# Last phase with hid and the maxima in PSUM, moments taken in layer 1, powers in bulk, and the rounding constant from a two-bit mask and a ScalarE pass

**Profiler page.** One profiled execution on the slowest core, in us unless ns is written; L12 is line 12 of the kernel. 1 busy time (PEld: TensorE's weight loads), 2 busy tenths in 40 slices (PEclk: granted clock), 3 DMA queues, 4 the chain that ended last, 5 costly groups with the idle time before them and its releaser, 6 DMA issues. The chain is left out here.

```text
span 1783.8 us, 45975 instructions
## 1 busy us (share of the span) xinstructions
PE 1379.6 (77%) x11754; PEld 966.6 (54%) x11755; DVE 1399.2 (78%) x4640; ACT 750.2 (42%) x1837; POOL 1149.0 (64%) x1257
## 2 busy tenths in 40 slices
PE   2998888888862859999962878787877886776776
PEld 1665555555541547888851545454544544554554
DVE  5688888888866459888874777777777776999997
ACT  1555555554531125555531444444443444333332
POOL 2037777777776743444427777777777742888884
PEclk9999999898975979999985777768887788789788
DMA  5432222222213746777752222222222210000000
GB/s 178 116 130 70 68 66 65 66 68 65 66 51 84 213 117 198 213 219 216 215 159 56 64 65 65 63 65 63 66 63 65 64 48 2 12 15 15 18 15 21
DMA packets 218820, 155.53 MB, mean 87 GB/s; under 512 B 93954, under 2 KB 201860, under 8 KB 217860
## 3 DMA queue, kind: packets, MB, share of 16 engines
q0 software_dynamic: 31744, 65.08, 12.4%
q1 hardware_dynamic: 113268, 44.61, 9.3%
q10 hardware_dynamic: 73744, 45.09, 8.7%
HBM read 87.55 MB, written 67.11 MB: 87 GB/s over the span
## 5 line engine op out<-in xcount | busy, mean ns | idle before, releaser
L383 POOL DMA_INDIRECT rows<-rows_out,slot x384 | 370.8, 966 | 132.9 <-issue 125.9
L371 POOL DMA_INDIRECT rows_in<-to_send,slot x324 | 315.0, 972 | 96.5 <-issue 92.3
L463 PEld LDWEIGHTS pt_ps<-const_sb,probs 128*128 128x128 f32 x1024 | 116.5, 149 | 226.4 <-issue 221.8
L675 DVE SCALAR_TENSOR_TENSOR x_all<-rows,weights,x_all 128x128 f32 (+1 forms) x384 | 133.5, 348 | 125.0 <-DMA rows<-rows_out,slot 122.2
L463 PE MATMUL pt_ps<-const_sb,probs 128*128 128x128 f32 x1024 | 177.6, 300 | 67.1 <-ACT probs_t L598 66.1
L1268 POOL DMA_DIRECT2D xin<-rows_in x224 | 120.6, 538 | 161.5 <-issue 151.5
L628 ACT ACTIVATE probs<-score_ps 128x512 f32<-128x512 f32 x256 | 142.7, 595 | 111.7 <-PE score_ps L440 108.4
L869 DVE TENSOR_REDUCE neg_max<-score_ps 128x8 bf16<-128x512 f32 x256 | 169.5, 684 | 24.7 <-PE score_ps L430 23.3
L504 PE MATMUL b_ps<-v_sb,probs_t 128*64 128x18 f32 x4096 | 170.5, 217 | 6.4 <-ACT probs_t L618 0.2
L430 PE MATMUL score_ps<-k_sb,q_sb 64*64 64x512 f32 x1024 | 173.2, 754 | 0.0
L504 PEld LDWEIGHTS b_ps<-v_sb,probs_t 128*64 128x64 f32 x4096 | 145.7, 143 | 39.5 <-issue 23.2
(11 more groups left out here) (239 smaller groups left out, 3274.6 us busy)
## 6 DMA issues: line engine op xcount, KB each, us to landing
rows_out<-yout ACTq DMA_DIRECT2D x112, 256.0 KB, 2.7
cx<-in_ctx SPq DMA_DIRECT2D x256, 64.0 KB
xin<-rows_in SPq DMA_DIRECT2D x224, 64.0 KB, 2.0
xin<-rows_in POOLq DMA_DIRECT2D x224, 64.0 KB, 2.8
rows<-rows_out,slot POOLq DMA_INDIRECT x384
rows_in<-to_send,slot POOLq DMA_INDIRECT x324, 2.2
x_all<-in_x SPq DMA_DIRECT2D x4, 1024.0 KB, 10.2
rows_in<-zeros ACTq DMA_DIRECT2D x4, 1024.0 KB, 5.7
```

Source lines behind the costliest of these rows:

```text
L371: pool.indirect_dma_start(M["rows_in"][:, :], bass.IndirectOffsetOnAxis(ap=slot[:, s.k % 4, j:j + 1], axis=0), to_send[:, s.k % 4, :], Non ...
L383: pool.indirect_dma_start(rows[:, s.k % 2, j, :], None, M["rows_out"][:, :], bass.IndirectOffsetOnAxis(ap=slot4[:, s.k % 4, j:j + 1], axis ...
L463: mm = pe.transpose(pt_ps[:, c, :], probs[:, (s.k - 1) % 2, (4 * r + c) * P:(4 * r + c + 1) * P], ident)
L675: v.scalar_tensor_tensor(out=xt, in0=rows[:, b, n - 1, :], scalar=at_tile(M["weights"], t)[:, n - 1:n], in1=xt, op0=ALU.mult, op1=ALU.add) ...
```

**Old kernel.**

- time, median of three runs (range): 1787.65 us (1785.76 to 1793.82)
- profiled execution, its span: 1785.96 us, 1783.8 us
- busy over the span: PE, VectorE, ScalarE, GpSimd: 1379.6, 1399.2, 750.2, 1149.0 us
- 1200 to 1300 us (attention of layer 1): PE, VectorE, ScalarE, GpSimd busy: 78.4, 75.2, 41.8, 75.0 us
- 1580 to 1740 us (last phase): VectorE busy, GpSimd busy: 160.0, 138.8 us

**Reference program.**

```python
def fp4_quant_dequant(x):                      # blocks of 16 along the last dim
    xb = x.reshape(shape[:-1] + (shape[-1] // BLOCK, BLOCK))
    scale = jnp.max(jnp.abs(xb), axis=-1, keepdims=True) / 6.0
    scale = jnp.maximum(scale, jnp.float32(1e-12))
    xn = xb / scale
    idx = jnp.searchsorted(_MID, jnp.abs(xn))  # grid 0 .5 1 1.5 2 3 4 6
    q = _GRID[idx] * jnp.sign(xn) * scale
    return q.reshape(shape)
...
x = x + jnp.tanh(g_xattn[1]) * _L1_xattn_ref(_layernorm(x), ctx_1024, Wq, bq, Wk, bk, Wv, bv)
gate = fp4_linear(_layernorm(x), w_gate)       # 128 -> 352, inputs and weights rounded
y = fp4_linear(_layernorm(x), w_up)
h = silu(gate) * y
x = x + jnp.tanh(g_ffn[1]) * fp4_linear(h, w_down)   # h rounded too, 352 -> 128
```

**Patch.** The attention phase of layer 1 takes the moments of each finished tile into mv1 and has one more step; the powers for three quarters of the tiles are one GpSimd operation in its last steps, those of the rest one operation at the start of the last phase. In the last phase the product of silu and the other half is written back to PSUM, the block maxima go to PSUM, h and x share one array for scale and reciprocal, and the rounding constant comes from a mask of two bits and a ScalarE pass in place of an exponent mask and a VectorE pass. The lags of x go down by one, h's final product and the sum stand in different steps, and the phase has 40 steps in place of 39.

```diff
+REST = 3 * T // 4
+
+
+def first_moments(v, M, lo, hi):
+
+    return v.tensor_scalar(M["var0"][:, lo:hi, :], M["mv1"][:, lo:hi, 1:2], EPS, None, ALU.add)
+
+
+def first_shifts(v, M, lo, hi):
+
+    return v.scalar_tensor_tensor(out=M["mean0"][:, lo:hi, :], in0=M["mv1"][:, lo:hi, 0:1], scalar=-1.0,
+                                  in1=M["rstd0"][:, lo:hi, :], op0=ALU.mult, op1=ALU.mult)
+
+
 def attention_phase(nc, M, layer):
 
 
...
+                if s.const and s.s == T + ln_lag + 2:
+                    pool.wait_ge(M["var_done"], 1)
+                    nc.gpsimd.tensor_tensor(M["rstd0"][:, 0:REST, :], M["var0"][:, 0:REST, :],
+                                            M["minus_half"][:, 0:1].unsqueeze(1).to_broadcast([P, REST, 1]),
+                                            ALU.pow).then_inc(M["rstd_done"], 1)
...
+            def moments_out(s):
+
+                b = s.k % 2
+                if lag(s, z + 4):
+                    t = s.back(z + 4)
+                    dve.wait_ge(added.sem, added.count(s.back(1), 2))
+                    apart()
+                    v.bn_stats(stats_out[:, b, :], at_tile(x_all, t)).then_inc(moments.sem, 1)
+                    dve.wait_ge(moments.sem, moments.count(s, 1))
+                    apart()
+                    v.bn_aggr(mv_out[:, b, :], stats_out[:, b, :]).then_inc(moments.sem, 1)
+                    dve.wait_ge(moments.sem, moments.count(s, 2))
+                    v.tensor_copy(at_tile(M["mv1"], t), mv_out[:, b, :]).then_inc(moments.sem, 1)
+                if s.const and s.s == T:
+                    dve.wait_ge(moments.sem, moments.count(s.back(1)))
+                    first_moments(v, M, 0, REST).then_inc(M["var_done"], 1)
+                if s.const and s.s == LAST:
+                    dve.wait_ge(M["rstd_done"], 1)
+                    first_shifts(v, M, 0, REST).then_inc(M["shift_done"], 1)
+                    dve.wait_ge(moments.sem, moments.count(s))
+
...
                 routing(s, 2)
+                if layer == 1:
+                    moments_out(s)
                 add_up(s, 1)
...
+TOP_BITS = 0x40800000
+STEP_ONE = 1.25 * 2.0 ** 22
...
+        hid = u_ps[:, :, 0:F]
+        amax = u_ps[:, 0, F:F + HB + XB]
+
...
+                if lag(s, 4):
+                    pool.wait_ge(h_sum.sem, h_sum.count(s))
+                    nc.gpsimd.tensor_tensor(h_blocks(q, b ^ 1), h_blocks(q, b ^ 1), h_blocks(c, b ^ 1), ALU.subtract)\
+                        .then_inc(h_end.sem, 1)
+                    pool.wait_ge(h_end.sem, h_end.count(s, 1))
+                    pool.wait_ge(ht.sem, ht.count(s.back(1)))
+                    nc.gpsimd.tensor_tensor(in_blocks(hq[:, b, :, :]), h_blocks(q, b ^ 1), each(scale, b ^ 1, 0, HB),
+                                            ALU.mult).then_inc(h_end.sem, 1)
                 if lag(s, 0):
-                    pool.wait_ge(ln.sem, ln.count(s))
-                    nc.gpsimd.tensor_tensor(rstd[:, b, :, :], var_eps[:, b, :, :],
-                                            M["minus_half"][:, 0:1].unsqueeze(1).to_broadcast([P, 2, 1]),
-                                            ALU.pow).then_inc(rs.sem, 1)
-                for a in x_arrays(s):
+                    pool.wait_ge(magic_x.sem, magic_x.count(s))
+                    nc.gpsimd.tensor_tensor(x_blocks(q, b), x_blocks(t, b), x_blocks(c, b), ALU.add)\
+                        .then_inc(x_end.sem, 1)
+                    pool.wait_ge(x_end.sem, x_end.count(s, 1))
+                    nc.gpsimd.tensor_tensor(x_blocks(q, b), x_blocks(q, b), x_blocks(c, b), ALU.subtract)\
+                        .then_inc(x_end.sem, 1)
+                    pool.wait_ge(x_end.sem, x_end.count(s, 2))
                     pool.wait_ge(xt.sem, xt.count(s.back(1)))
-                    round_off(nc.gpsimd, pool, a)
-                for a in h_arrays(s):
-                    pool.wait_ge(ht.sem, ht.count(s.back(1)))
-                    pool.wait_ge(a.sem, a.count(7))
-                    nc.gpsimd.tensor_tensor(a.r, a.r, a.c, ALU.subtract).then_inc(a.end.sem, 1)
-                    pool.wait_ge(a.end.sem, a.end.count(s, 1))
-                    nc.gpsimd.tensor_tensor(a.out, a.r, a.each_scale, ALU.mult).then_inc(a.end.sem, 1)
+                    nc.gpsimd.tensor_tensor(in_blocks(xq[:, b, :, :]), x_blocks(q, b), each(scale, b, HB, HB + XB),
+                                            ALU.mult).then_inc(x_end.sem, 1)
+            pool.wait_ge(M["var_done"], 2)
+            nc.gpsimd.tensor_tensor(rstd[:, REST:T, :], M["var0"][:, REST:T, :],
+                                    M["minus_half"][:, 0:1].unsqueeze(1).to_broadcast([P, T - REST, 1]),
+                                    ALU.pow).then_inc(M["rstd_done"], 1)
             run_steps(pool, (8, NP), LAST, body)
 
...
+                for l, of, masked, done in ((3, h_blocks, h_q, magic_h), (0, x_blocks, x_q, magic_x)):
+                    if lag(s, l):
+                        act.wait_ge(masked.sem, masked.count(s))
+                        nc.scalar.activation(of(c, b), of(c, b), ACT.Identity, bias=step_one[:, 0:1],
+                                             scale=STEP_ONE).then_inc(done.sem, 1)
...
-                h, x = h_arrays(s), x_arrays(s)
-                if lag(s, 1):
-                    dve.wait_ge(rs.sem, rs.count(s.back(1)))
-                    dve.wait_ge(xn_c.sem, xn_c.count(s.back(2)))
-                    v.scalar_tensor_tensor(out=shift[:, b ^ 1, :, :], in0=mv[:, b ^ 1, :, 0:1], scalar=-1.0,
-                                           in1=rstd[:, b ^ 1, :, :], op0=ALU.mult, op1=ALU.mult).then_inc(shift_c.sem, 1)
-                if lag(s, 4):
-                    dve.wait_ge(silu.sem, silu.count(s.back(1)))
-                    dve.wait_ge(gu.sem, gu.count(s.back(1)))
-                    dve.wait_ge(hq_c.sem, hq_c.count(s.back(1), 4))
-                    v.tensor_tensor(hid[:, :, :], sg[:, b ^ 1, :, :], u_ps[:, :, 0:F], ALU.mult).then_inc(hid_c.sem, 1)
-                if lag(s, 0):
-                    own_wait(dve, idle)
-                    for u in range(2):
-                        ins = v.bn_stats(stats[:, u, :], one(s, u))
-                    ins.then_inc(ln.sem, 1)
-                for a in h:
-                    dve.wait_ge(hq_end.sem, hq_end.count(s.back(2)))
-                    largest(v, dve, a)
-                if lag(s, 0):
-                    dve.wait_ge(ln.sem, ln.count(s, 1))
-                    own_wait(dve, idle)
-                    for u in range(2):
-                        ins = v.bn_aggr(mv[:, b, u, :], stats[:, u, :])
-                    ins.then_inc(ln.sem, 1)
-                for a in x:
-                    dve.wait_ge(xq_end.sem, xq_end.count(s.back(2)))
-                    largest(v, dve, a)
-                if lag(s, 0):
-                    dve.wait_ge(ln.sem, ln.count(s, 2))
-                    dve.wait_ge(rs.sem, rs.count(s.back(2)))
-                    v.tensor_scalar(var_eps[:, b, :, :], mv[:, b, :, 1:2], EPS, None, ALU.add).then_inc(ln.sem, 1)
-                quantise(v, dve, h + x)
-                for a in h:
-                    dve.wait_ge(a.sem, a.count(6))
-                    v.tensor_tensor(a.r, a.t, a.c, ALU.add).then_inc(a.sem, 1)
-                if lag(s, 6):
-                    dve.wait_ge(down.sem, down.count(s))
-                    x2 = two(s.back(6))
+                if lag(s, 7):
+                    dve.wait_ge(down.sem, down.count(s.back(1)))
+                    x2 = two(s.back(7))
                     v.scalar_tensor_tensor(out=x2, in0=y_ps[:, 0:2 * P].rearrange("p (u d) -> p u d", d=D),
                                            scalar=M["tanh_g"][:, 3:4], in1=x2, op0=ALU.mult, op1=ALU.add)\
                         .then_inc(x_done.sem, 1)
+                if lag(s, 4):
+                    dve.wait_ge(magic_h.sem, magic_h.count(s.back(1)))
+                    dve.wait_ge(h_end.sem, h_end.count(s.back(1)))
+                    v.tensor_tensor(h_blocks(q, b ^ 1), h_blocks(t, b ^ 1), h_blocks(c, b ^ 1), ALU.add)\
+                        .then_inc(h_sum.sem, 1)
+                if lag(s, 3):
+                    dve.wait_ge(silu.sem, silu.count(s.back(1)))
+                    dve.wait_ge(gu.sem, gu.count(s.back(1)))
+                    v.tensor_tensor(hid, sg[:, b ^ 1, :, :], hid, ALU.mult).then_inc(hid_c.sem, 1)
+                    dve.wait_ge(hid_c.sem, hid_c.count(s))
+                    v.tensor_reduce(h_tiles(amax[:, 0:HB]), by_tile(hid), AX_X, ALU.max,
+                                    apply_absolute_value=True).then_inc(h_q.sem, 1)
+                if lag(s, 0):
+                    dve.wait_ge(xn_c.sem, xn_c.count(s))
+                    dve.wait_ge(both_q.sem, both_q.count(s.back(1), 1))
+                    v.tensor_reduce(amax[:, HB:HB + XB], in_blocks(xn[:, :, :]), AX_X, ALU.max,
+                                    apply_absolute_value=True).then_inc(x_q.sem, 1)
```

(144 more changed lines are left out.)

2 lines of the change are left out of this document (removed).

**Estimate beforehand.** The prediction took mutually exclusive VectorE and GpSimd operations to bound the last phase and GpSimd's gathers to pace layer 1. 1787.65 - 28 - 6 + 2 + 2 gave about 1757 us, 1728 to 1779 in 8 of 10 cases.

**After the run.** The edit saved 1.3% of the run time.

The changed kernel takes 1766.97 us in the median of four runs (1765.64 to 1769.26), the kernel before 1788.82 us (1785.76 to 1793.82): a ratio of 0.9872, 95% interval 0.9856 to 0.9888, or 22 us less. The profiled executions differ by 17.9 us of span (1783.8 and 1765.9 us), because the profiled execution of before was one of its shortest.

What follows compares the result with a forecast made beforehand.

Steps and rivals of the forecast that it cites:

- the full steps: Last phase, some 31 steps: 7.3 us each, 0.9 us less than before, 28 us in all.
- the filling steps: Start of the last phase, before h work: these lose the chain moments, power, shift, about 6 us gained.
- The constant on ScalarE: Last phase: both constant passes leave VectorE, 0.8 us; step 7.7 us if GpSimd idles while ScalarE's constant comes first.
- The added step: Last phase: one more step costs 2 us.
- Layer 1: Attention phase: 0.65 us more VectorE work per tile, GpSimd's gathers set the pace; costs 2 us, mostly its extra step.
- The way to a slower kernel: Moments delay layer 1's gathers, 40 us; the ScalarE pass keeps the last phase at 8 us: 1810 us; slower 0.06.

**Why the prediction was right, and where its sum was off.**

The forecast was 1757 us with 1728 to 1779; measured were 1767. The direction and the mechanism in the full steps were right, the gain was 22 us where 31 were forecast. One term of the sum, that of the filling steps, had the wrong sign.

**What made the kernel faster.** In the last phase VectorE and GpSimd take turns: a VectorE operation with two SBUF operands, or one at the double rate (704 elements in 515 ns), and a large GpSimd operation do not run at once. A step of two tiles lasts as long as the turns added up. The change takes work out of the turns. Most of it is one operand: the 704-element product scaled by the inverse reads PSUM, and fell from 1600 to 891 ns. With that operand alone put back in SBUF, the changed kernel took 1784.4 us instead of 1767.0, so 17.5 of some 22 us hang on it; the step rose from 7.54 to 8.07 us of the 8.34 before. SBUF is not slow in itself: the same product with both inputs in SBUF took 0.89 us where GpSimd had no h work yet. That it is turns and not VectorE's amount of work was shown from both sides: the moments, epsilon, shift and power taken out of the old last phase alone left 1788.5 us and a step of 8.34 us; and a needless 0.89 us VectorE operation that reads only PSUM, added to the changed kernel, lengthened the step by 0.05 us. The Trainium skill says this in "SBUF — State Buffer", section "SBUF: two separate sides": VectorE and GpSimd share one pair of ports as an exclusive lock, taken by VectorE for a performance mode that uses two ports or for two SBUF inputs against a GpSimd operation that reads SBUF. The traces agree on who waits for whom: reading PSUM took the 704-element product out of it, 1.48 us to 0.89.

The remaining 4 to 5 us are not shown piece by piece. The joined scale and reciprocal and the new lags were not tried alone, and what the moved moments are worth was tried in the old last phase only, not in the changed one with its shorter turns.

**The full steps: 28 us forecast for 31 of them, 26.3 measured.** The 31 intervals between GpSimd's h operations became 26.3 us shorter, 22.6 in the 28 full steps and 3.7 in the three last ones without x work. I had taken the old step as 8.2 us and forecast 7.3, between 7.1 if the turns interleave without a gap and 7.7 if GpSimd idles for the constant; they are 8.34 and 7.54. So the gain was 0.81 us a full step for the 0.9 forecast, and it came that near with some luck: both steps were set too short, and the last three, which I had counted as full ones, gained 1.2 us each. A plain step took 7.42 us: the turns, and 0.31 us in which VectorE adds a result out of PSUM while GpSimd still awaits ScalarE's constant. Twelve of the 28 steps take 0.2 to 0.45 us longer, so the mean is 7.54.

**The constant on ScalarE.** I counted its passes as 0.8 us taken off VectorE, and the longer way through ScalarE as at worst the gap. With the constant made on VectorE again, the step was 7.67 us and the kernel 1769.7 us, against 7.54 and 1767.0: most of what VectorE saves in turns (0.64 us) is given back while GpSimd waits for ScalarE (1.64 us idle a step; 0.88 before).

**The filling steps: 6 us gained in the forecast, 2.0 us lost.** This is the step that failed. I reasoned that the first steps of the last phase, before there is h work, lose the chain of moments, power and shift. They did, and the first normalisation came 2.1 us after the last x of the attention, where it had been 2.9. But the power of the last 16 tiles, 2.90 us on GpSimd, is awaited by VectorE ahead of its first maxima, though the first steps don't need it: the maxima start at 1507.75 with their input ready at 1505.58, 2.17 us later. That is read from the trace; no run took this wait away. The steps behind it did not get shorter either: from the first maxima to the first product of silu and the other half are 11.0 us, 10.1 before. The way through ScalarE for the constant is not the reason: from the last x to that product are 16.1 us in the changed kernel, 15.9 with the constant made on VectorE, and 16.0 with the moments moved out alone, against 13.9 before. So the loss comes with the moved moments; 1.3 us of it lie ahead of the first maxima, where the wait for the power stands, and for the 0.9 us behind them the cause is open.

**The added step: 2 us forecast.** The stretch after GpSimd's last h operation grew by 0.5 us.

**Layer 1: 2 us forecast.** First gather to last x grew by 2.7 us in the changed kernel's trace, from 565.5 to 568.2. But in the traces of five kernels with the same added moments the stretch took 563.5, 564.6, 568.2, 568.3 and 568.7 us, so a cost of 2 us can't be told from scatter. The added work fits for the reason forecast: GpSimd's gathers, 965 ns and some 0.3 us of issue each, set the pace, and VectorE's wait for their rows shrank from 125.0 to 74.9 us to hold the new work.

The way to a slower kernel that I named, moments that delay the gathers and a ScalarE pass that keeps the step at 8 us, did not come about: first to last gather took 521.8 us before and 522.4 after, and the step is 7.54 us.

**What to carry to other kernels.**

A VectorE that is busy all the time may be waiting inside its instructions. Compare each instruction's mean with that of one of the same size and another kind of operand, and look whether its end follows a GpSimd instruction's end. Where it does, count the step as the sum of the operations that exclude each other, and move operands (here one to PSUM was enough) before removing instructions; in these steps what was outside the turns cost and brought next to nothing. When work is taken from every step and done in bulk, start what the first steps need before what they don't, or the bulk stands in the queue ahead of them.

**What the runs showed of the hardware.**

- A waiting operation does not add its whole length after the other's end. The 704-element product takes 0.89 us alone (the one at 1513.79 us of the kernel before) and ended 0.74 us (kernel before) and 0.76 us (product in SBUF) after GpSimd's operation; the mask, 0.53 us alone (the one at 1522.74 us of the changed kernel, before GpSimd has h work), ended 0.38 us after. So some 0.15 us of each seem to run outside the exclusion. The section of the Trainium skill named above has the lock held for the whole instruction; these ends come a little earlier than that, and here the measurement decides, though an instruction's first and last moments may lie outside its data traffic, which no run here separates.
- GpSimd's power of two numbers is outside the turns, in effect: it took 0.69 us in the first filling steps and 1.60 us beside VectorE's masks and products, which kept their 0.51, 0.41 and 0.28 us beside it. Removing it from the last phase, together with the moments, left the step at 8.34 us.
- A VectorE instruction on 44 or 2 numbers, of the kind that runs at the double rate and with input and output in SBUF, is held until GpSimd's operation ends as one on 704 is: 1.34 and 0.78 us, against 0.17 when GpSimd was free.
- GpSimd's gathers kept their pace (965 ns each, 966 before) with 0.65 us more of VectorE work a tile beside them.
